# Ranking graph nodes: 16 classes of neighbor counts summed with a triangle matrix, in place of one key comparison per node tile

**Profiler page.** The page is one execution under the profiler, slowest core; times in us unless marked ns, Lnnn a source line. Parts: engine busy times, 40 slices in busy tenths (PEclk is TensorE's granted clock), DMA queues, the critical chain, the costliest instruction groups (busy, mean ns, idle before and its releaser), DMA issues.

```text
span 1494.9 us, 30572 instructions
## 1 busy us (share of the span) xinstructions
PE 1267.7 (85%) x11697; PEld 841.3 (56%) x11697; DVE 1151.2 (77%) x2132; ACT 1112.7 (74%) x2099; POOL 671.6 (45%) x1012
## 2 busy tenths in 40 slices
PE   5787898989998999999898988989898988788632
PEld 4656565666566665666466565667466644354310
DVE  3224278878698878989798879988898978989980
...
GB/s 132 113 117 140 168 119 137 108 176 104 139 81 179 113 174 88 124 116 179 58 130 166 102 148 19 194 138 147 76 136 145 65 137 17 96 108 34 16 16 14
DMA packets 119052, 166.97 MB, mean 112 GB/s; under 512 B 58830, under 2 KB 59486, under 8 KB 118888
## 3 DMA queue, kind: packets, MB, share of 16 engines
...
HBM read 114.23 MB, written 50.59 MB: 110 GB/s over the span
## 4 chain that ended last, share of the span: by engine, by line
PE 44%; DVE 21%; ACT 15%; POOL 10%; issue 7%; DMA 2%; ACTq 0%; POOLq 0%; DVEq 0%; SPq 0%
PE psL L521 11%; PE psG L609 10%; PE psT L532 5%; DVE OHB L1135 4%; ACT VR L792 3%; ACT RM L799 3%; DVE HUB L1204 3%; PE psT L553 3%; DVE HUB L1203 3%; ACT JUNK L809 3%; PE psT L568 3%; POOL out L1454 2%; PE psT L557 2%; PE psM L655 2%; PE psT L560 2%
## 5 line engine op out<-in xcount | busy, mean ns | idle before, releaser
L609 PE MATMUL psG<-OHB,HL 128*64 128x384 f16 (+5 forms) x3584 | 366.8, 350 | 26.0 <-DVE OHB L1135 16.5
L609 PEld LDWEIGHTS psG<-OHB,HL 128*64 128x64 f16 x3584 | 204.7, 113 | 149.3 <-issue 27.3
L521 PE MATMUL psL<-H0A,AT 128*128 128x65 f32 x2048 | 266.0, 289 | 4.4 <-DVE H0A L1064 3.7
L521 PEld LDWEIGHTS psL<-H0A,AT 128*128 128x128 f32 x2048 | 257.5, 205 | 16.1 <-issue 14.1
L1420 POOL DMA_INDIRECT rows<-VR,IDX x128 | 151.8, 1186 | 149.1 <-ACT JUNK L832 109.2
L1203 DVE TENSOR_TENSOR HUB<-HUB 128x1472 f32<-128x1472 f32 (+6 forms) x224 | 182.4, 814 | 42.1 <-ACT HUB L937 38.5
L532 PE MATMUL psT<-UM,NEIT 128*128 128x512 f16 (+3 forms) x1024 | 168.9, 306 | 27.9 <-ACT VR L792 16.0
L824 ACT ACTIVATE VR<-psT 128x512 f16<-128x512 f32 x256 | 148.5, 596 | 53.1 <-PE psT L560 47.5
L1204 DVE TENSOR_TENSOR HUB<-HUB 128x1472 f32<-128x1472 f32 (+6 forms) x224 | 183.9, 821 | 0.1
L1454 POOL DMA_INDIRECT out<-FR x128 | 149.1, 1165 | 37.8 <-issue 36.3
L799 ACT ACTIVATE RM<-VR,SK 128x1024 f16<-128x1024 f16 x128 | 141.3, 1143 | 13.9 <-POOL SK L1389 13.5
...
## 6 DMA issues: line engine op xcount, KB each, us to landing
AT<-in_adjt SPq DMA_DIRECT2D x128, 512.0 KB, 4.8
RR<-rows SPq DMA_DIRECT2D x128, 288.0 KB, 2.9
...
rows<-VR,IDX POOLq DMA_INDIRECT x128, 4.1
out<-FR POOLq DMA_INDIRECT x128
...
```

The source lines that it names most:

```text
L521: m = e.matmul(ps["L"][:, 65 * t:65 * t + 65], AT[:, n % RING, kk, t * P:t * P + P], H0A[:, T * b + 2 * kp + kk, :], start=(kp == kk == t ...
L609: m = e.matmul(bk[C * b:C * b + C, 0:cols], HL[:, part, (2 * g + b) % 3, k, :], OHB[:, n % 2, b, kk * cols:kk * cols + cols], start=(k == ...
```

**Timings so far.**

| | before |
|---|---|
| device time, median of 3 | 1492.82 us (1488.5 to 1495.54) |
| profiled execution: its own time, span | 1496.66 us, 1494.9 us |
| PE (TensorE matmul) busy | 1267.7 us, 85% |
| DVE (VectorE) busy | 1151.2 us, 77% |
| ACT (ScalarE) busy | 1112.7 us, 74% |
| POOL (GpSimd) busy | 671.6 us, 45% |
| mean granted TensorE clock | 0.938 |

**Computes.**

```python
h = relu(layernorm(x)); x = x + (adj / clip(adj.sum(2), 1)) @ h
h = relu(layernorm(x))
neigh = (adj_ > 0) & ~eye
rank = cumsum(neigh, -1) - neigh
nb = neigh.sum(-1)
skip = where(nb > 10, (nb + 1) // 2, 1)
rem = neigh & (skip > 1) & (rank % skip == skip - 1) & mask; rem = rem | rem.T
nd = where(rem, 0, adj_) > 0
s = sort(where(nd[..., None], h[:, None], inf), axis=2)
agg = sum over tau in (.25, .5, .75) of w * interpolated quantile tau of s
x = x + mask * (relu((h + agg) @ W1 + b1) @ W2 + b2)
```

**Modification.** Each node is put in one of 16 classes by its neighbor count (limits 1, 2, ... 8, 10, 12, 16, 24, 32, 48, 64). GpSimd makes GE, "count is at least limit", and IN, "node is in this class". 16 matmuls of one PSUM bank add up, for each node and class, how many nodes stand ahead of it: all of higher classes, and of its own class those with a lower number. ScalarE copies the 128 results out once, VectorE picks the node's own class and adds. The comparisons of the keys on ScalarE go (8 for each graph), so do the transposed counts and the key matmuls. The T bank ring of PSUM grows from 2 to 3, the S banks, which hold the coefficients of the weighing, shrink from 2 to 1. The turned features of both graphs of a pair go into one bank and are copied out by one instruction of 128 partitions, not by two of 64. The order string is made anew. The order inside a class is by node number and no longer by exact count.

```diff
-            def counts_up(g, b):
-                w.wait_ge(o_thin, 2 * (2 * g + b + 1))
-                e.transpose(t_free("dg", g, b)[0:T, 0:P], SK[:, 0, :], idf).then_inc(t_full, 1)
-
-            def keys(g, b):
-                w.wait_ge(t_empty, t_use("dg", g, b) + 1)
-                for ch in range(2):
-                    o = t_free("key", g, b, ch)
-                    for j in range(4):
-                        at = (4 * ch + j) * P
-                        m = e.matmul(o[:, j * P:j * P + P], TILE[:, at:at + P], NBT[:, :], start=(j == 0),
-                                     stop=(j == 3), skip_group_check=True)
-                    m.then_inc(t_full, 1)
+            def nodes_ahead(g, b):
+                w.wait_ge(o_cls, 2 * g + b + 1)
+                o = t_free("key", g, b)[:, 0:T * CLASSES].rearrange("p (t c) -> p t c", c=CLASSES)
+                ones = UM[:, P:2 * P]
+                e.matmul(o, CH[:, CH_PRE, :], GE[:, :, 0:CLASSES], start=True, stop=False, skip_group_check=True)
+                for t in range(T - 1):
+                    e.matmul(o[:, t + 1:T, :], ones, GE[:, t, 0:CLASSES].unsqueeze(1).to_broadcast([P, T - 1 - t, CLASSES]),
+                             start=False, stop=False, skip_group_check=True)
+                for t in range(1, T):
+                    e.matmul(o[:, 0:t, :], ones, GE[:, t, 1:CLASSES + 1].unsqueeze(1).to_broadcast([P, t, CLASSES]),
+                             start=False, stop=False, skip_group_check=True)
+                e.matmul(o, CH[:, CH_REST, :], GE[:, :, 1:CLASSES + 1], start=False, stop=True,
+                         skip_group_check=True).then_inc(t_full, 1)
...
-            def rank(g, b):
-                u = t_use("key", g, b, 1)
+            def ahead(g, b):
+                u = t_use("key", g, b)
                 w.wait_ge(t_full, u + 1)
...
-                for t in range(T):
-                    w.wait_ge(a_rank, (T - 1) * (2 * g + b) + t - 1) if t > 1 else None
-                    m = e.activation(JUNK[:, t % 2, :], psT[:, :, :].rearrange("p i c -> p (i c)"), ACT.Sign, bias=SK[:, 5, t:t + 1],
-                        accum_out=RS[:, t:t + 1])
...
+                e.activation(AHEAD[:, :, :].rearrange("p t c -> p (t c)"), t_bank(u)[:, 0:T * CLASSES], ACT.Copy
+                             ).then_inc(t_empty, 1)
...
+            def place(g, b):
...
+                e.tensor_tensor(PLACE[:, :, :], AHEAD[:, :, :], IN[:, :, :], ALU.mult).then_inc(v_in, own.up())
+                w.wait_ge(v_in, own.n)
+                e.tensor_reduce(RS[:, :], PLACE[:, :, :], AX, ALU.add).then_inc(v_rank, 1)
...
+            def classes(g, b):
...
+                e.tensor_tensor(GE[:, :, :], nb.unsqueeze(2).to_broadcast([P, T, CLASSES + 1]),
+                                CF[:, CF_STEP:CF_STEP + CLASSES + 1].unsqueeze(1).to_broadcast([P, T, CLASSES + 1]),
+                                ALU.subtract).then_inc(o_in, own.up())
+                w.wait_ge(o_in, own.n)
+                e.tensor_scalar(GE[:, :, :], GE[:, :, :], 0.0, None, ALU.is_ge).then_inc(o_in, own.up())
...
+                e.tensor_tensor(IN[:, :, :], GE[:, :, 0:CLASSES], GE[:, :, 1:CLASSES + 1], ALU.subtract).then_inc(o_cls, 1)
...
             def turned_down(g, rt):
...
-                e.activation(Z[C * b:C * b + C, g % 2, rt * P:rt * P + P], t_bank(u)[C * b:C * b + C, 0:P],
-                             ACT.Copy, scale=HSCALE).then_inc(t_empty, 1)
+                e.activation(Z[:, g % 2, rt * P:rt * P + P], t_bank(u)[:, 0:P], ACT.Copy, scale=HSCALE).then_inc(t_empty, 1)
...
-            return psT[:, u % 2, :]
+            return psT[:, u % TB, :]
...
-                if u >= 2:
-                    w.wait_ge(t_empty, u - 1)
+                if u >= TB:
+                    w.wait_ge(t_empty, u + 1 - TB)
...
-                bk = ps[f"S{u % 2}"]
+                bk = ps["S"]
                 w.wait_ge(o_coef, g + 1)
-                if u >= 2:
-                    w.wait_ge(v_wm, u - 1)
+                if u:
+                    w.wait_ge(v_wm, u)
```

More of the change, by code:

```diff
@@ L25 @@
 RING = 3
+TB = 3
 ORDER = (
[L28 to L47, removed]
@@ new lines @@
+    "AcsssUSccSSSSRMsUMsSsscMcSSDDDDMhAADAWDDDDDDDDRlXUNNDfDDUUDDNTTnBBnngMMABBAUUrrBBBBrrrrhMrrlssAAAcks"
+    "sscWsscsUcMsssSSSSRMcsssUsUSccsAcSSSMLLAADDMDDMWDDDDDDDDDFFFRNNDDLLTFFFULLDDDTMFFFULMULddmmBBBBMBeBB"
+    "BddrrFFrrrrrrfNmmFsVgssAAssAssssdssUdtUUkchmeccAScdsMUmdssVmWceSSmSdRvdccsmsmdDMLecAAAUdSeDMDDLKKAKK"
+    "KKvmDDDmWSDDDdDdSSKKDDeTMMRBBlmmBBDDDDrrDNFdFFrTLdremNmedNLdGBBBmmddBXFrFFUreUUmmgorrsssssesnsddcAnA"
+    "LLmmenkFAFQFMcssccsLLddcMssmtscsUscsKmUtAtMKAGMSSSSScdWtDDDDdtFFSFmQQUmeSSLLDDUDRtddMDDTFFFMttUAmMAA"
@@ new lines @@
+    "UMBtWRDDDDLLmQQtDDDhDDQQtFFFtUUleBMBLLBQMAQNtFAFTQQAFUNrrBBBMMBQUddLtrLerrrrrQJJJmmNeddgFAkJJWfssfss"
+    "sssssatUsQtFssmhccmcQQssQddeQmmcSAcSSSRddFemmcQLLdmdttAtttmsttMMtttttQQselUccUASMQMeQSDDQQDDQQQSSADD"
+    "DWQDDDDKDRQdQQDFXFQdmQQFKQQQDDDDDTUBBTmLEFBBEEeddmmVNBBBVrrLdNgBrrEEEUUderrrmrmtFFNddEEennnmmssssGMv"
+    "ssssssddevALAMLGcocmmUUKKKcKKcEMdsEdWAAkKKKSSsSScmQFFFmeSeEMssssdQQRdtDDDDDMmmcctcUUtAeLDLSDDSDQQSFF"
+    "TUFMtddtAAAMWmLBBBBMDDDQQLmDUUUtrrFFddFmmRhDDLLDDDaFFTQQFtMleAAMeLALBBBQBQrrUNFUJJJFFQrJJLArrrNgMMtL"
@@ new lines @@
+    "NkUsstsssssshUAAsssssstWlOAddtssQQccmmdcdemmQQtddccmmQSQcSSSStSRcctSSMUQOtedetMttttdFFFttmMtAmttWMLL"
+    "dRdDDfDDDeQQmtDDNmdtDdDNmtNFFTXUUUDQmDQFnQdDDQQnfDDDLLDQQdVQQDTAgnQQAeKBBBBBBBVmMQBMrrmArrrQrFUrQrFs"
+    "sssssssssssQQdQdFEMLLeAKWvKKUmKccsmKKKccsddMeekmmEEtddAmmcSSddeecsSSsKKmcmeRUUtddSDDEEEDDcFtMSSFFmmt"
+    "vLLFEEUFAFMttSEDdoGMtEdDLDLtDDeFFEFQMQAQGAWmQQRtDUDDLLDmFFFQUUAADDeDDDddTTQmtMLLBBBtmhBFFFQQMtLQQrrg"
+    "BBBBeFlMrLrFQFtrddrrrUmmsssJJJsssJsstLLUeccOOddAAQcQstmJssmcQddUNWNNkeMSstmUmSSSRddQsssscmtccemQQAdd"
@@ new lines @@
+    "MMMttcttttUtttAAtSeSmSSDDDtmhADMtlQWedDDQQDDDDDDDQaRUUfUFQNFDDmDDFdQQLDKTAABBQQdmLTgQQXBBBBBQQmBdQrr"
+    "rrrrFFrrQQmdssssNAQQQNsssssssssQEefndVEEFmcnmeddkcnemccmVscGMMdsKdmmWeeEEEcUUtSSMvcsKKKSSvddMmmALLKK"
+    "KeARFUFFUdcdoLLtMUEEDDDSDtSSmAFFAADDSmtMUdDQDDWEdDDDFKKtttMGDEeLLTDDMDDDEUUBBBQQBFFFRTttmMMrrQQmLLFF"
+    "FAAdQBrdBQBBmQQemMhLALrtQQeUrrrrFssslWFFQJJssJsssJJUsssOLONddtQammLQccdccdfFgeUmmQQtNddtNkMeSAmmcSSS"
+    "teFtRsssstDDFUQQLVttDDsddtfAAtctttDDMMtMmUQttttAtdQQcScMQmmUVdQQALSSSevDQmQQhWRQdDDQQedFDQQDFQlDUUDQ"
@@ new lines @@
+    "QFmNDDDQQNmQEDNXEELLDndTGEEEnTdFFvKgKmendFBBBBBBmBBAAAdLLEEEMrrrrmrrmrrkeeddMsKKKWsssscKKUssUscccAtm"
+    "mKoEKsKssddMMssSSSSEmmeeRddDDDAmmeddtDDUsscQccsMUUMSAcSStFAAmdFFtWmUDDDeQSDQDDDDtQQtMmQQLLdUtDDDDDFF"
+    "TTtFMLQQtBBmLBBQQRFFFUddmmBBBQBMMtQrrrrLLheFFFrrAAQrArULLOltMessJsJFFFsstLsssJJJgtsLssNFFQQddmmtNeQQ"
+    "tccWdAcUUOcdMNtAmmftddFktALLsssstmmdtedcScGcsmUSSSSmRQteeddcMmmttdMMthQQemUttdtSttAMSSAQaQFmKDDQQdQl"
+    "fWFFQQRdmQDQDNQdQDmNQQQKQDDDDDDQQDDUAELeLFFXFmdemTNndeUUnDDmDDDLdnmMddAmmLBBBBddTeeEBBKFrrVrrFFmmddB"
@@ new lines @@
+    "rLLArgKMFFFeVtBKmErvmrvodKKkMKKssssssUsdsQctKmmssssWssesstGUQQdtccccSSdSSEEEQeQtMQQRUAmQQtUDDDDQQmtS"
+    "MccAheUcQSSSLMMLttADDDGAAtDDMWQQtEEFFREJEEFDUDDDUMtJtAAtLLJFFFDMDUJJtLLDDDFFFQQTTtUlLBBBBBBBMdLdNmmB"
+    "QQddmmrreeFAFMgAtQtrrNrrrrOtFkddsssUUtssUtststQtQttmmtttOssssccQQdQNsQQeLLscsaAQQccccmQSdSSSmdQWQssR"
+    "QQdeMQfQmUDDDDFFmAFQeQQEEDDDDDdSmdchLLAmKKEdFFSTmdlSSVKKmddABBWfKeeEEmEDDKKDDVmdKdDDDDrrDKKtvTmmeBre"
+    "BBBBBddgvFMMMmrmrrrrREELddmmoeessNEsssssdLdFstNctmFFmNtLLdtcOssssdEEetksssstQmFFcFQQctQQccmtddQQmcmc"
@@ L63 @@
+    "tQQtheSSeQQSSSSSSLLGtJtJtFFFQLLtJtOJtFFFJtLLQtFFfFltQQQfddLLGtmmQQtdettdttFmFmdtdmVVmFQdtdtQQeemmQQd"
+    "demQQdammQdQQeQvdQKQQKQQKLLQQKmQdQKFFFEmmeevddKKmLmdKLFFFdommeddKQetGmmddLEGEKmmeeddFtEEELEEtEtFFLLm"
+    "mFFFttEEdmtdmQQddemmtQeeJtQQQtJtQQtQQtJtQttQtaJJttQQttQQQtttttQtttQQQQQQQQQQQQQQQQQQQEEOOEEEEEEEEEOO"
 )
@@ L100 @@
 }
-CF_ID, CF_BIASQ, CF_WQ, CF_EPS, CF_UNMARK, CF_KEY, CF_DST, CF_CAP, CF_BIASP, CF_N = (
-    0, 128, 131, 134, 135, 136, 144, 152, 160, 163)
+CF_ID, CF_BIASQ, CF_WQ, CF_EPS, CF_UNMARK, CF_DST, CF_CAP, CF_BIASP, CF_STEP, CF_N = (
+    0, 128, 131, 134, 135, 136, 144, 152, 155, 172)
+STEPS = (-1, 1, 2, 3, 4, 5, 6, 7, 8, 10, 12, 16, 24, 32, 48, 64, 2 * N)
+CLASSES = len(STEPS) - 1
 COEFS_N = 3 * P
@@ L110, in packed @@
     return 16 * (rt - 1) + 2 * d + b if rt < 4 else 48 + 8 * (rt - 4) + 2 * d + b
-(CH_ID, CH_4K, CH_OFF, CH_SEL) = range(4)
+(CH_ID, CH_4K, CH_OFF, CH_SEL, CH_PRE, CH_REST) = range(6)
 MARK_UP = 1023.5
@@ L189, in prepare @@
             add("N", "n1", g, b, part)
-        for c, kind in (("h", "hi"), ("l", "lo"), ("g", "dg"), ("k", "key")):
+        for c, kind in (("h", "hi"), ("l", "lo"), ("g", "cls"), ("k", "key")):
             add(c, kind, g, b)
@@ L203, in fill @@
                 add("F", "pos", g, b, rt)
-                add("F", "turn", g, b, rt)
+            add("F", "turn", g, rt)
     def coefficients(g):
@@ L274, in plan @@
         at[c] += 1
```

(117 more changed lines are left out.)

50 lines of the change are left out of this document (13 added, 37 removed).

**Effect.** Run time went down by 3.6%.

The changed kernel takes 1439.43 us (median of 10 runs, 1432.61 to 1451.52), the kernel before in the same series 1493.9 us (1488.22 to 1501.19). The ratio is 0.964, 95% interval 0.9608 to 0.9672: 54 us less.

A forecast was written before the change was run, and what follows sets the result against it. PE and DVE together were taken to set the end, with ACT as the engine they wait for. Of some 130 us of reachable PE gaps, 37 us would be won, giving 1456 us, range 1420 to 1489 us.

The forecast's parts named there:

- ACT loses some 180 of 1112.7 us: ScalarE's busy time: 140.2 us of comparisons, 26.7 us of reading, some 17 us by merged turns go; copies return about 4 us.
- The 26.7 us of reading: On ScalarE, reading the sums of the 128 comparisons, counted as removed in addition to their 140.2 us.
- 10.6: Us that a run of eight comparisons, 1.32 us each, was said to hold ScalarE in each graph, making PE's next bank wait.
- PE gives up 11.8 us of key matmuls and gets 256 short ones, about the same: On TensorE, the key matmuls removed and the short matmuls added were taken to cost about equal time, 11.8 us.
- A quarter to a third of 130 us of gaps, 37 us, as won, by the freer ACT and the third T bank: Of PE's 227 us without work, some 130 us were gaps within the change's reach; 37 us of them would be won.
- The 130 us: PE's gaps within reach: 227 us without work, leaving out about 31 in the first 100 us and 64 in the last 95.
- DVE gains an estimated 8 us: On VectorE, two small added instructions for each graph, an estimated 8 us in all.
- POOL gains about 2 us for each graph: On GpSimd, about 2 us of added work for each graph, for which it had room.
- The way to a slower end: One S bank puts about 0.5 us of wait on most of 160 coefficient steps: 1508 us; chance of slower 0.08.

**Why the prediction was right in its size, and where a step failed.**

The forecast was 1456 us, 1420 to 1489; the kernel took 1439.43 us.

The main cause of the measured 54 us is a lighter ScalarE together with an order string and a third T bank made to go with it; the ranking by itself gives no gain. The new ranking alone, in the old order with the old banks, took 1522.98 us, 26 us over the kernel before. From there the new order with three T banks and one S bank took 1479.18 us (44 us less). That kernel still turned each graph's features into a bank of their own with a copy of their own; with the turns merged it took 1439.43 us (40 us less, with TensorE 27.6 us less busy and 16.5 us less idle). Taken the other way, from the changed kernel, 132.4 us of ScalarE time given back cost 117 us (1556.78), and the old banks in the new order cost 88 us (1526.96).

Order and banks only pay together. With three T banks and one S bank, turns apart, the old order took 1601.98 us and the new one 1479.18, 123 us less. With two and two, the new order took 1526.96 us even with the turns merged, no less than the old order's 1522.98 with the turns apart.

- "ACT loses some 180 of 1112.7 us." It lost 168.9. With the ranking alone changed ACT's busy time fell by 139.2 us, near the 140.2 us that the 128 comparisons took without the reading of their sums. The 26.7 us of reading, added as a term of its own, ran beside the next comparison: in the trace of before, comparisons of 1.11 us start 1.09 us apart, with a reading of about 0.21 us between them. The first run of eight held ACT from 65.51 to 74.39 us, 8.9 us and not 10.6. The merged turns gave 15.6 us (34.3 to 18.7). The rest, some 14 us, was in no term: instructions that both kernels have took less busy time in the new order (activations of RM 137.5 us where 141.3), and why is open.
- "PE gives up 11.8 us of key matmuls and gets 256 short ones, about the same." The ranking added 4.0 us: 20.6 us new against 11.8 and 4.8 us of keys and transposed counts. But the forecast gave the merged turns no effect on PE. They halved the busy time of their matmuls, 55.1 to 28.6 us, two thirds of the 39.4 us that PE lost; the rest is spread over groups whose matmuls are the same in both kernels. PE's own saving is the term whose absence made the forecast gain too small.
- "A quarter to a third of 130 us of gaps, 37 us, as won, by the freer ACT and the third T bank." This is the step that failed. PE's idle time fell by 21.5 us, not by 37. And a freer ACT closes no gaps of itself: with the ranking alone changed, PE idled 241.2 us (1520.3 less 1279.1) against 227.2 before, 30.2 us of it for GpSimd's classes, on a step where PE had waited 7.9 us for GpSimd before. The 130 us leave out the first 100 us of the span as a stretch in which no rank is made, but the first graph's comparisons start at 65.5 us.
- The third T bank, which the forecast took together with ACT, is worth about 40 us even in the old order (1641.63 to 1601.98 us, one S bank in both).
- "DVE gains an estimated 8 us." The two new instructions take 8.7 us.
- "POOL gains about 2 us for each graph." The three instructions that make the classes take 31.2 us, 2.0 us for each graph, but the keys and some copies went: with the ranking alone POOL's busy time rose by 1.9 us in all. The 41.9 us of the changed kernel came for the most part with the new order and banks (701.2 us of busy POOL with the turns still apart, 673.5 with the ranking alone).
- The way to a slower end, that the single S bank puts a wait on most coefficient steps, was real. The forecast counted 160 steps, which are VectorE's products; the steps that wait for the bank are 136. It gave 15 us over the old time without a working. In the old order with two T banks the single S bank, its rows moved to just ahead of their product, cost 119 us, with 71.6 us of PE waiting for the weighed products and 120.3 us of DVE waiting for the rows. In the changed kernel the same two waits are 39.8 and 12.6 us. The new order hides the larger part, as the forecast said it had to.

So the forecast came near by two errors of opposite sign, which is luck: gaps taken as too easily won, and TensorE's own saving left out. What stays open: the cause of the 26 us of the ranking alone, as a kernel that did without PE's 30.2 us of waiting for the classes, by making the ranks later, took 1550.42 us; and what a new order or the merged turns alone would have given the kernel before, with its comparisons kept. Neither was tried, so it is not shown that the 54 us needed the new ranking. A string made for one design is not the best one for any of the mixed kernels either.
